# Row table filled in pieces, preparation reordered, five units gathered early, attention's drain spread by one step

## The chip, the cores and the metric

The kernel runs on one core of one Trainium2 chip. The metric is the device time of one execution in microseconds (us). The core has five engines that run their own instruction streams and meet by semaphores: PE (matmuls; its weight loads are shown as PEld), DVE and ACT (elementwise), POOL (GpSimd, which here issues every indirect DMA) and SP (which issues most of the direct DMAs). A row whose engine ends in q (SPq, ACTq) is the issue of a DMA.

## The reference

There are 50000 nodes with 128 features in `x` and 25000 edges (`src`, `dst`, sorted by `dst`, and 64 features each). Two residual blocks follow each other:

```
for l in 0..2:                               # block 1, GIN
    agg = segment_sum(h[src], dst)           # sum over the edges that end in a node
    z   = (1 + eps[l]) * h + agg
    h   = relu(z @ W1[l] + b1[l]) @ W2[l] + b2[l]
x = layernorm(x + concat(x, h1, h2, h3) @ Wf + bf)

Q = x[src] @ Wq + bq;  K = x[dst] @ Wk + bk;  V = x[dst] @ Wv + bv     # block 2, 8 heads of 16
scores = (Q * K).sum per head / 4 + edge_attr @ Wb + bb
alpha  = softmax of scores over the edges with the same dst
x = layernorm(x + segment_sum(alpha * V, dst) @ Wo + bo)
```

## The kernel before

A node with no incoming edge needs no neighbour, so the whole chain of block 1 and the second norm can be computed for it densely. The nodes that do have edges get a second row in the tables: rows N.. of `y1_table`, `y2_table`, `x1_table` hold one row per edge, of which the last edge of each `dst` carries the right value. The kernel runs five stages; each is a block, and between two blocks all engines meet at a barrier.

1. `prepare` (L164 to L425). SP copies the edge lists to DRAM and loads them as index rows (L248, L250); ACT issues 19 weight loads (L284), all on the semaphore `w_in`, for all of which PE and DVE wait (L333, L369). PE forms the weight products, DVE the index columns. POOL first makes `own` with one iota (L288): for each of the 50000 nodes its own number, 16 times, 3.2 MB, which SP stores into `row_of_node` (L243). SP ends with the store of attention's constants (L258) and waits for it and for the table.
2. `nodes_and_first_layer` (L433 to L924), the dense stage, in 49 steps. A step takes two tiles of 512 nodes through three layers (PE, ACT), both norms (DVE), and two tiles of 256 edges through the first layer. POOL issues in its own order, written out by hand: `gather(i)` takes 8 indirect gathers of 128 rows (L887, L891) and waits for PE's turn of the step before (`te_done`); between two of them stand 8 others. In the first half these are `put_slots` (L898): they scatter the row numbers of the edges that count over the table `row_of_node`, and so must come after the table's own numbers. In the second half they are `find_rows` (L907): they look up in the table the row of each edge's source.
3. and 4. `edge_layer` for layers 1 and 2, each 98 units of 256 edges. POOL gathers the unit's 2 x 128 rows into one of four buffers (L1049) and may be at most four units ahead of PE's `turn` (L1062).
5. `attention`, again 98 units, from the last edge to the first. The unit n's stages are spread over the steps of a software pipeline, `straight(UNITS, [(stage, lag), ...])`: at step s an engine runs each stage for unit s - lag, in the order of the list. LAG is 22. The softmax goes in batches of 14 units. The first half of a unit is gather (-2), turn (0), project (1), scores (2). The output half begins at LAG: `weights_and_values` (PE, L1466, L1468, into the one PSUM bank `sv`), `take_values` (ACT, L1506), `weigh` (DVE, L1657), `out_rows` (PE, L1476, L1478), then the norm on DVE and ACT, and POOL's `scatter` (L1394) at LAG + 5. After the last gather 29 units are still to be scattered; this is called the drain below.

Of the kernel before, what the change touches and what calls it, by code (L numbers as in the profile page):

```python
# [6 lines left out]
I32 = mybir.dt.int32  # L7
# [9 lines left out]
H = 8  # L17
# [11 lines left out]
RING = 4  # L29
LAST_NODE = N - NT  # L30
# [4 lines left out]
WORDS = 16  # L35
LN_EPS = 1e-5
# [50 lines left out]
def lay_out(nc, ctx):  # L87
# [49 lines left out]
    m.slots = sb("slots", [P, EP])  # L137
    return m
# [24 lines left out]
def prepare(nc, m, a):  # L163

    with ExitStack() as ctx:
# [12 lines left out]
        own = sb("own", [125, N // 125, WORDS], I32)  # L178
# [21 lines left out]
        owned = sem("owned")  # L200
        lists = sem("lists")
        own_out = sem("own_out")
# [5 lines left out]
        idx_done = sem("idx_done")  # L208
        w_in = sem("w_in")
# [19 lines left out]
        def _(sp):  # L229
# [23 lines left out]
            sp.wait_ge(att_made, 3)  # L253
# [5 lines left out]
            sp.wait_ge(own_out, 16)  # L259
            sp.wait_ge(att_out, 16)  # L260

        loads = [
            (m.W1_0[:, :], a["W1"][0]), (W1[:, 0, :], a["W1"][1]), (W1[:, 1, :], a["W1"][2]),
            (W2[:, :, :], a["W2"].rearrange("l k n -> k l n")),
            (Wf[:, :, :], a["Wf"].rearrange("(l k) n -> k l n", k=P)),
            (m.Wq[:, :], a["Wq"]), (m.Wk[:, :], a["Wk"]), (m.Wv[:, :], a["Wv"]), (m.Wo[:, :], a["Wo"]),
            (m.b1[:, :], a["b1"].rearrange("l k -> k l")),
            (b2[:, :], a["b2"].rearrange("l k -> k l")),
# [8 lines left out]
        ]  # L277
        W_DMAS = len(loads)
# [52 lines left out]
        def _(pe):  # L331
            pe.wait_ge(id_made, 2)
            pe.wait_ge(w_in, 16 * W_DMAS)  # L333
# [3 lines left out]

            pe.wait_ge(floats, 4)
            for q in range(4):
                nc.tensor.transpose(pT[q][:, 0:P], rows_f[:, q, 0, :], m.ident[:, :])  # L340
                last = nc.tensor.transpose(pT[q][:, P:TILES], rows_f[0:LO, q, 1, :], m.ident[0:LO, 0:LO])
                last.then_inc(turned, 1)
# [8 lines left out]

            pe.wait_ge(cols_ready, 4)
            nc.tensor.matmul(pT[0][:, 0:P], W2T[:, 2, :], Wf[:, 3, :], start=True, stop=True)
            nc.tensor.matmul(pT[2][:, 0:1], W1[:, 0, :], b2[:, 0:1], start=True, stop=True)
            nc.tensor.matmul(pT[2][:, 1:2], W1[:, 1, :], b2[:, 1:2], start=True, stop=True)
# [3 lines left out]
            last.then_inc(products, 1)  # L359

        @block.vector
        def _(dve):
# [6 lines left out]
            dve.wait_ge(w_in, 16 * W_DMAS)  # L369
# [4 lines left out]
            nc.vector.tensor_copy(m.bo[:, :, :], bo1[:, :].unsqueeze(1).to_broadcast([P, NR, P])  # L374
                                  ).then_inc(consts, 1)
            dve.wait_ge(att_clear, 1)
            nc.vector.tensor_copy(att[0:ED, C_BIAS + (BG - 1) * H:C_BIAS + BG * H],
                                  Wb1[:, 0:1].to_broadcast([ED, H])).then_inc(att_made, 1)
            nc.vector.tensor_scalar(m.scale[:, :], m.scale[:, :], 1.0, None, ALU.add).then_inc(small, 1)
# [3 lines left out]
            dve.wait_ge(id_made, 2)  # L383
            nc.vector.tensor_tensor(m.W0f[:, :], Wf[:, 0, :], m.ident[:, :], ALU.add).then_inc(consts, 1)
            dve.wait_ge(index_in, 128)
            for q in range(4):
                nc.vector.tensor_copy(rows_f[:, q, 0, :], rows_i[:, q, 0, :])
                nc.vector.tensor_copy(rows_f[0:LO, q, 1, :], rows_i[0:LO, q, 1, :]).then_inc(floats, 1)
            for q in range(4):
                dve.wait_ge(turned, q + 1)  # L390
                nc.vector.tensor_copy(cols[:, q, :], pT[q][:, 0:TILES]).then_inc(cols_ready, 1)
            dve.wait_ge(cols_ready, 4)
# [12 lines left out]
            dve.wait_ge(products, 2)  # L405
            nc.vector.tensor_copy(m.MG1[:, :], pG[:, 0:2 * P]).then_inc(prod_out, 1)
            nc.vector.tensor_copy(m.MG2[:, :], pG[:, 2 * P:4 * P]).then_inc(prod_out, 1)
# [11 lines left out]

            dve.wait_ge(picks, 3)  # L420
            by_head = att[0:BP, C_SEL:C_SEL + BG * P].rearrange("p (k h d) -> p h k d", k=BG, h=H)
            nc.vector.tensor_copy(att[0:BP, C_HEAD:C_HEAD + H], by_head[:, :, 0, 0]).then_inc(att_made, 1)
            dve.wait_ge(att_made, 2)
            nc.vector.tensor_reduce(out=att[0:BP, C_HEAD:C_HEAD + H], in_=by_head[:, :, :, 0],
                                    axis=mybir.AxisListType.X, op=ALU.add).then_inc(att_made, 1)  # L425

def node_rows(t, start):  # L430

# [780 lines left out]
def attention(nc, m, a, out):  # L1212


    with ExitStack() as ctx:
# [189 lines left out]
        def _(pe):  # L1405
# [22 lines left out]
            def scores(n, q):  # L1428
# [4 lines left out]
                if n % BG == 0:  # L1433
                    reuse(pe, sc_ready, b - 1)
# [292 lines left out]
```

## Time and profile before

| | |
|---|---|
| median of 3 runs | 2192.46 us (2186.35 to 2199.11) |
| profiled execution | 2188.06 us, of it 2186.4 us span |
| busy: PE / PEld | 1849.5 us (85%) / 1541.7 us (71%) |
| busy: POOL / DVE / ACT | 1576.4 us (72%) / 1505.6 us (69%) / 1205.2 us (55%) |
| mean granted TensorE clock | 0.922 |

The stages begin at 0, 52.9, 1084.9, about 1352 and 1627 us. The shares are averages over stages with different limits, so each stage is read by itself. The trace rows have start, duration, engine, line, operation, output<-input, shapes, count, and in brackets how long the engine had been idle before and what ended it. POOL's indirect DMAs are about 0.95 us long with 0.30 us between them; that gap is the engine's own ("issue"). A PEclk of 1.00 is 2.4 GHz, 0.50 is 1.2 GHz.

### The profile page before, as it was taken

The numbers are of one execution on the slowest core, as the hardware profiler recorded it, in microseconds if no ns is written. First come the engines' busy times: TensorE is split into PE (matmuls) and PEld (weight loads), VectorE is DVE, ScalarE is ACT, GpSimd is POOL, SyncE is SP. The second block draws the span as 40 slices with busy tenths as digits, with TensorE's granted clock in tenths as the row PEclk, the third lists the DMA queues.
The fourth block names the chain that finished last, engine by engine and source line by source line (L and its number), as shares of the span: only waits on it lengthen the run. The fifth ranks groups of instructions, "written<-read, shape, count | busy, mean of one in ns | idle before, by whom it ended". The sixth has DMA issues, their size and how long they took to land. (4 is left out here: it accounts for less than half of the span.)

```text
span 2186.4 us, 45767 instructions
## 1 busy us (share of the span) xinstructions
PE 1849.5 (85%) x11647; PEld 1541.7 (71%) x11647; DVE 1505.6 (69%) x5481; ACT 1205.2 (55%) x2859; POOL 1576.4 (72%) x1586
## 2 busy tenths in 40 slices
PE   1999999999999999999576665777759988888874
PEld 1899999999999999999554443555546766666653
DVE  2477777777777777777667775999975656655653
ACT  0556556556556556556366664677754545555443
POOL 2777777777777777777477775777757677777755
PEclk9999999999999999999899998555559999999998
DMA  3555656656655655655467775555553222222200
GB/s 114 162 187 187 207 187 190 207 186 192 203 179 190 206 178 193 205 176 196 137 176 204 206 202 161 145 146 149 146 137 80 55 61 61 61 61 58 54 23 11
DMA packets 347747, 321.22 MB, mean 147 GB/s; under 512 B 79871, under 2 KB 259970, under 8 KB 347268
## 3 DMA queue, kind: packets, MB, share of 16 engines
q1 hardware_dynamic: 293684, 244.75, 34.6%
q0 software_dynamic: 50176, 74.55, 14.0%
q10 hardware_dynamic: 3808, 1.06, 0.2%
q8 instruction: 27, 0.44, 0.1%
q14 instruction: 52, 0.42, 0.1%
HBM read 138.65 MB, written 186.04 MB: 149 GB/s over the span
## 5 line engine op out<-in xcount | busy, mean ns | idle before, releaser
L1049 POOL DMA_INDIRECT gs_l<-y_table,src_row x392 | 394.5, 1006 | 152.9 <-issue 86.2
L1394 POOL DMA_INDIRECT out_dram<-fin_at,final_to x196 | 199.2, 1016 | 90.2 <-issue 51.8
L887 POOL DMA_INDIRECT gs<-in_x_dram,src_idx x196 | 189.7, 968 | 99.5 <-issue 58.8
L1062 PE MATMUL pt_l<-ident,gs_l 128*128 128x128 f32 x392 | 109.1, 371 | 176.1 <-DMA gs_l<-y_table,src_row 176.1
L1384 POOL DMA_INDIRECT gs_at<-x_table,src_row x196 | 198.6, 1013 | 76.9 <-issue 54.6
L907 POOL DMA_INDIRECT src_row<-row_of_node,src_word x196 | 197.7, 1009 | 59.7 <-issue 59.7
L898 POOL DMA_INDIRECT row_of_node<-slot_row,slot_to x196 | 194.6, 993 | 59.8 <-issue 59.5
L891 POOL DMA_INDIRECT gd<-in_x_dram,dst_idx x196 | 188.2, 960 | 59.7 <-issue 59.7
L1062 PEld LDWEIGHTS pt_l<-ident,gs_l 128*128 128x128 f32 x392 | 48.6, 171 | 250.3 <-issue 124.2
L616 PE MATMUL yb<-MG,r 128*128 128x128 f32 x1568 | 191.0, 275 | 0.0
L616 PEld LDWEIGHTS yb<-MG,r 128*128 128x128 f32 x1568 | 186.6, 192 | 2.5
L853 DVE TENSOR_TENSOR u<-ob,cf 128x512 f32<-128x512 f32 x98 | 67.3, 686 | 174.2 <-PE ob L637 164.1
L709 ACT ACTIVATE xT<-chain 128x512 f32<-128x512 f32 x98 | 58.5, 597 | 216.1 <-PE ob L637 156.3
L814 DVE BATCH_NORM_STATS2 stats<-u 128x6 f32<-128x128 f32 x784 | 171.0, 280 | 6.8
L1141 DVE TENSOR_TENSOR_SCAN agg_l<-same,agg_l,msg_l 128x256 f32<-128x256 f32 (+1 forms) x196 | 146.6, 748 | 41.1 <-ACT msg_l L1098 34.1
L1506 ACT ACTIVATE v_at<-sv_at,bqkv 128x256 f32<-128x256 f32 x98 | 46.5, 475 | 201.3 <-PE sv_at L1468 201.3
L1098 ACT ACTIVATE msg_l<-pt_l,c 128x256 f32<-128x256 f32 x196 | 91.3, 466 | 117.6 <-PE pt_l L1062 117.5
L713 ACT ACTIVATE r<-chain,beta,scale 128x512 f32<-128x512 f32 x196 | 151.8, 774 | 0.3 <-PE chain L624 0.3
L636 PE MATMUL ob<-MG,r 128*128 128x128 f32 x784 | 151.6, 275 | 0.0
L637 PE MATMUL ob<-G,r 128*128 128x128 f32 x784 | 151.6, 275 | 0.0
L635 PE MATMUL ob<-MG,r 128*128 128x128 f32 x784 | 151.6, 275 | 0.0
L634 PE MATMUL ob<-W0f,xT 128*128 128x128 f32 x784 | 151.5, 275 | 0.0
(210 smaller groups left out, 5404.3 us busy)
## 6 DMA issues: line engine op xcount, KB each, us to landing
x_in<-in_x_dram SPq DMA_DIRECT2D x98, 256.0 KB
y_table<-y1s SPq DMA_DIRECT2D x98, 256.0 KB
y_table<-y2s SPq DMA_DIRECT2D x98, 256.0 KB
x_table<-x1s SPq DMA_DIRECT2D x98, 256.0 KB, 2.1
out_dram<-fins SPq DMA_DIRECT2D x98, 256.0 KB, 3.1
skip_in_l<-skip_rows SPq DMA_DIRECT2D x196, 128.0 KB
dst_wide<-dst_list SPq DMA_DIRECT2D x49, 256.5 KB
y_table<-rows_s SPq DMA_DIRECT2D x98, 128.0 KB
```

The lines of the kernel that those rows point to most:

```text
L616: last = nc.tensor.matmul(yb[h][:, j * P:(j + 1) * P], src[h][:, j * P:(j + 1) * P], w, start=True, stop=True)
L635: nc.tensor.matmul(ob[:, j, :], r1[h][:, cut], m.MG1[:, P:2 * P], start=False, stop=False)
L713: nc.scalar.activation(dst[h][:, :], chain[h][:, :], ACT.Relu, bias=bias, scale=scale).then_inc(ready[h], 1)
L814: nc.vector.bn_stats(stats[h][:, n, j, :], src[h][:, j, :]).then_inc(stats_ready[n][h], 1)
L887: nc.gpsimd.indirect_dma_start(out=gs[h][:, j, :], out_offset=None, in_=a["x"], in_offset=bass.IndirectOffsetOnAxis(ap=m.src_idx[:, col:co ...
L891: nc.gpsimd.indirect_dma_start(out=gd[h][:, j, :], out_offset=None, in_=a["x"], in_offset=bass.IndirectOffsetOnAxis(ap=m.dst_idx[:, col:co ...
L898: nc.gpsimd.indirect_dma_start(out=m.row_of_node.rearrange("(n w) o -> n (w o)", w=WORDS), in_=m.slot_row[:, col:col + WORDS], in_offset=None,
L907: nc.gpsimd.indirect_dma_start(out=m.src_row[:, col:col + 1], out_offset=None, in_=m.row_of_node, in_offset=bass.IndirectOffsetOnAxis(ap=m ...
L1049: nc.gpsimd.indirect_dma_start(out=gs[q][:, j, :], out_offset=None, in_=src_table, in_offset=bass.IndirectOffsetOnAxis(ap=m.src_row[:, col ...
L1062: last = nc.tensor.transpose(pt[q % 2][:, j * P:(j + 1) * P], gs[q][:, j, :], m.ident[:, :])
L1384: nc.gpsimd.indirect_dma_start(out=gs[q][:, j, :], out_offset=None, in_=m.x1_table, in_offset=bass.IndirectOffsetOnAxis(ap=m.src_row[:, co ...
L1394: nc.gpsimd.indirect_dma_start(out=out, in_=fin[q][:, j, :], in_offset=None, out_offset=bass.IndirectOffsetOnAxis(ap=m.final_to[:, col:col ...
```

## The change

- Preparation: the iota and the store of `own` leave it. The weight loads are split: five first (W2, Wf, W1, b2; `w_first`), fourteen after them (`w_in`). PE and DVE do the weight products before the index columns, and wait for `w_in` only where its tensors are read.
- Dense stage: `row_of_node` gets its own numbers here, in 10 chunks of 125 x 640 numbers, by an iota on POOL (`own_rows`) into two buffers and a store by SP. Chunks 0 and 1 come after `gather(0)`, chunks 2 to 9 after `gather(1)`; a chunk waits for the store of the chunk two before it, and `put_slots(0)` for all stores. SP's ten stores stand ahead of `store(0)`.
- End of the dense stage: POOL waits for the stores of `y1_table` and `skip_rows`, takes the gathers of layer 1's first five units into buffers of their own and waits for them. Layer 1's POOL starts with unit 5.
- PE's code of both edge layers is written out (`straight`) where it was a loop (`pipeline`).
- Attention: `out_rows` and all after it move one step later; `sv` gets two banks, `scores` gives one up; DVE waits for the constants at their first use.

```diff
@@ prepare, SP
-            sp.wait_ge(owned, 1)
-            sp.dma_start(m.row_of_node.rearrange("(p n) c -> p (n c)", p=125),
-                         own.rearrange("p n c -> p (n c)")).then_inc(own_out, 16)
...
-            sp.wait_ge(own_out, 16)
             sp.wait_ge(att_out, 16)
@@ prepare, ACT
+                for dst, src in first_loads:
+                    act.dma_start(dst, src).then_inc(w_first, 16)
                 for dst, src in loads:
                     act.dma_start(dst, src).then_inc(w_in, 16)
@@ prepare, POOL
-            nc.gpsimd.iota(own[:, :, :], pattern=[[1, N // 125], [0, WORDS]], base=0, channel_multiplier=N // 125
-                           ).then_inc(owned, 1)
@@ prepare, PE and DVE
-            pe.wait_ge(w_in, 16 * W_DMAS)
+            pe.wait_ge(w_first, 16 * FIRST_DMAS)
...
-            dve.wait_ge(w_in, 16 * W_DMAS)
+            dve.wait_ge(w_first, 16 * FIRST_DMAS)
@@ nodes_and_first_layer, SP
             load(0)
             load(1)
+            chunks = m.row_of_node.rearrange("(p c k) o -> c p (k o)", p=125, c=OWN)
+            for c in range(OWN):
+                sp.wait_ge(own_made, c + 1)
+                sp.dma_start(chunks[c], own[c % 2].rearrange("p n w -> p (n w)")).then_inc(own_stored[c % 2], 16)
             store(0)
@@ nodes_and_first_layer, POOL
+            def own_rows(c):
+                if c >= 2:
+                    pool.wait_ge(own_stored[c % 2], 16 * (c // 2))
+                nc.gpsimd.iota(own[c % 2][:, :, :], pattern=[[1, N // 125 // OWN], [0, WORDS]],
+                               base=c * (N // 125 // OWN), channel_multiplier=N // 125).then_inc(own_made, 1)
             gather(0)
+            own_rows(0)
+            own_rows(1)
             for i in range(half):
                 gather(i + 1)
+                if i == 0:
+                    for c in range(2, OWN):
+                        own_rows(c)
+                    for h in range(2):
+                        pool.wait_ge(own_stored[h], 16 * (OWN // 2))
                 put_slots(2 * i)
                 put_slots(2 * i + 1)
...
             pool.wait_ge(rows_found, 16 * TILES)
+            for h in range(2):
+                pool.wait_ge(y1_stored[h], 16 * STEPS)
+                pool.wait_ge(rows_stored[h], 32 * STEPS)
+            for col in range(EARLY * ER):
+                nc.gpsimd.indirect_dma_start(
+                    out=m.early[col // ER][:, col % ER, :], out_offset=None, in_=m.y1_table,
+                    in_offset=bass.IndirectOffsetOnAxis(ap=m.src_row[:, col:col + 1], axis=0),
+                ).then_inc(early_in, 16)
+            pool.wait_ge(early_in, 16 * EARLY * ER)
@@ edge_layer (early is 5 in layer 1, 0 in layer 2)
-            straight(UNITS, [(gather, 0)])
+            for n in range(early, UNITS):
+                gather(n, n % RING)
...
-            pipeline(pe, UNITS, [(turn, 0), (products, 2)] + [(turn_back, 5)] * final)
+            straight(UNITS, [(turn, 0), (products, 2)] + [(turn_back, 5)] * final)
@@ attention
-            straight(UNITS, [(scatter, LAG + 5), (gather, -2)])
+            straight(UNITS, [(scatter, LAG + 6), (gather, -2)])
...
             def weights_and_values(n, q):
-                reuse(pe, va_ready, n)
-                nc.tensor.matmul(sv[:, ET:2 * ET], m.Wv[:, :], edges_of(n), start=True, stop=True)
+                reuse(pe, va_ready, n - 1)
+                nc.tensor.matmul(sv[q % 2][:, ET:2 * ET], m.Wv[:, :], edges_of(n), start=True, stop=True)
...
-            straight(UNITS, [(turn, 0), (project, 1), (out_rows, LAG + 1), (scores, 2), (at_end(tops_up), 4),
+            straight(UNITS, [(turn, 0), (project, 1), (out_rows, LAG + 2), (scores, 2), (at_end(tops_up), 4),
```

POOL at the start of the dense stage, before. The rows begin with the second half of `gather(0)`, then `gather(1)`; `te_done0` and `te_done1` are PE's turns of step 0:

```order
L887 DMA gs<-in_x_dram,src_idx 128x128
L891 DMA gd<-in_x_dram,dst_idx 128x128
L887 DMA gs<-in_x_dram,src_idx 128x128 [waits nodes_te_done0]
L891 DMA gd<-in_x_dram,dst_idx 128x128
L887 DMA gs<-in_x_dram,src_idx 128x128
L891 DMA gd<-in_x_dram,dst_idx 128x128
L887 DMA gs<-in_x_dram,src_idx 128x128 [waits nodes_te_done1]
L891 DMA gd<-in_x_dram,dst_idx 128x128
L887 DMA gs<-in_x_dram,src_idx 128x128
L891 DMA gd<-in_x_dram,dst_idx 128x128
L898 DMA row_of_node<-slot_row,slot_to 50000x16 x8
```

The same place of the change, from the end of `gather(1)` on:

```order
L894 DMA gs<-in_x_dram,src_idx 128x128
L898 DMA gd<-in_x_dram,dst_idx 128x128
L923 IOTA own 125x640 [waits nodes_own_stored0]
L923 IOTA own 125x640 [waits nodes_own_stored1]
L923 IOTA own 125x640 [waits nodes_own_stored0]
L923 IOTA own 125x640 [waits nodes_own_stored1]
L923 IOTA own 125x640 [waits nodes_own_stored0]
L923 IOTA own 125x640 [waits nodes_own_stored1]
L923 IOTA own 125x640 [waits nodes_own_stored0]
L923 IOTA own 125x640 [waits nodes_own_stored1]
L905 DMA row_of_node<-slot_row,slot_to 50000x16 [waits nodes_own_stored1,nodes_own_stored0]
L905 DMA row_of_node<-slot_row,slot_to 50000x16 x7
```

Eight iotas, each behind a wait for a store, stand between `gather(1)` and the first `put_slots`; two more stand after `gather(0)`, without a wait.

PE in attention's drain, before, two units (`va_at0` is what DVE weighed for the even units, `va_at1` for the odd):

```order
L1466 MATMUL sv_at<-slots,Wv 128x256 [waits nodes_v_ready0]
L1468 MATMUL sv_at<-al_at0,consts_at 128x256 [waits nodes_x1_ready1]
L1476 MATMUL rows_at<-ident,slots 128x128 [waits nodes_v_ready0,nodes_fin_ready0]
L1478 MATMUL rows_at<-Wo,va_at1 128x128
L1476 MATMUL rows_at<-ident,slots 128x128
L1478 MATMUL rows_at<-Wo,va_at1 128x128
L1466 MATMUL sv_at<-slots,Wv 128x256 [waits nodes_v_ready0]
L1468 MATMUL sv_at<-al_at0,consts_at 128x256 [waits nodes_x1_ready1]
```

and of the change:

```order
L1502 MATMUL sv1_at<-slots,Wv 128x256 [waits nodes_v_ready0]
L1504 MATMUL sv1_at<-al_at0,consts_at 128x256 [waits nodes_x1_ready1]
L1512 MATMUL rows_at<-ident,slots 128x128 [waits nodes_v_ready0,nodes_fin_ready0]
L1514 MATMUL rows_at<-Wo,va_at0 128x128
L1512 MATMUL rows_at<-ident,slots 128x128
L1514 MATMUL rows_at<-Wo,va_at0 128x128
L1502 MATMUL sv0_at<-slots,Wv 128x256 [waits nodes_v_ready0]
L1504 MATMUL sv0_at<-al_at0,consts_at 128x256 [waits nodes_x1_ready1]
```

(The names of semaphores are those under which the slots were first used: v_ready0 counts `va_ready` here.) Before, the product of `va_at1` follows the `sv` of the same odd unit; now between a unit's `sv` and its product stands the `sv` of the next one, in the other bank.

## Rows read from the trace of the kernel before

**Rows 1.** Windows of 200, 120, 255 us: busy PE, PEld, DVE, ACT, POOL; PEclk, DMA share, GB/s.

```profile
800.00:1000.00 200.00, 200.00 (x1520) 182.96 (x1519) 149.03 (x596) 117.88 (x237) 152.74 (x156) 1.00 0.58 190
1200.00:1320.00 120.00, 80.56 (x371) 57.09 (x369) 87.45 (x186) 75.70 (x187) 91.66 (x94) 1.00 0.72 203
1345.00:1600.00 255.00, 179.96 (x724) 135.56 (x723) 226.48 (x890) 172.23 (x449) 191.21 (x188) 0.55 0.55 142
```

**Rows 2.** Timeline of the preparation: start us, us, engine, line, operation.

```profile
0.93 6.78 POOL L288 IOTA own<- 125x6400 int32 x1 [0.40 <-POOLq L1716]
...
7.74 0.25 SPq L243 DMA_DIRECT2D row_of_node<-own  x1
...
15.38 1.48 ACTq L284 DMA_DIRECT2D bb<-in_L_gnn_bb_dram  x1
...
36.02 0.29 DVE L370 COPY WW<-W 128x256 f32<-128x256 f32 x1 [32.19 <-DMA bb<-in_L_gnn_bb_dram]
...
47.46 0.34 SPq L258 DMA_DIRECT2D att_consts<-att  x1
52.88 0.83 SPq L538 DMA_DIRECT2D x_in<-in_x_dram  x2
```

**Rows 3.** Windows inside the preparation, columns as in rows 1.

```profile
24.00:28.00 4.00, 0.00 (x0) 0.00 (x0) 0.00 (x0) 0.00 (x0) 0.00 (x0) 1.00 0.30 130
...
48.00:52.00 4.00, 0.00 (x0) 0.00 (x0) 0.00 (x0) 0.00 (x0) 0.00 (x0) 0.50 0.73 302
```

**Rows 4.** DMA issues: count, KB each, median us to landing.

```profile
x_table<-x1s SPq DMA_DIRECT2D x98, 256.0 KB, 2.1
```

**Rows 5.** Timeline of the dense stage: POOL's gathers and PE's turns of them.

```profile
84.22 0.99 POOL L887 DMA_INDIRECT gs<-in_x_dram,src_idx  x1 [0.30 <-issue]
...
85.93 1.07 ACT L719 ACTIVATE y1s<-yb 128x512 f32<-128x512 f32 x2
...
107.60 0.38 PE L647 MATMUL e<-ident,gs 128*128 128x128 f32 x2
...
566.40 0.99 POOL L887 DMA_INDIRECT gs<-in_x_dram,src_idx  x1 [1.38 <-DMA row_of_node<-slot_row,slot_to]
...
1047.62 0.95 POOL L891 DMA_INDIRECT gd<-in_x_dram,dst_idx  x1 [0.30 <-issue]
...
1052.36 0.38 PE L647 MATMUL e<-ident,gs 128*128 128x128 f32 x2
```

**Rows 6.** Timeline: a long lookup of POOL and what DVE does there.

```profile
1056.34 0.68 DVE L840 TENSOR_TENSOR u<-x1s,bo 128x512 f32<-128x512 f32 x1
...
1056.38 1.47 POOL L907 DMA_INDIRECT src_row<-row_of_node,src_word  x1 [0.30 <-issue]
```

**Rows 7.** Timeline from the end of the dense stage to the end of layer 1's gathers.

```profile
1070.71 0.50 SPq L560 DMA_DIRECT2D skip_rows<-rows_s  x1
...
1084.91 0.95 POOL L1049 DMA_INDIRECT gs_l<-y_table,src_row  x1 [20.80 <-POOLq L147]
...
1089.09 0.69 PE L1062 MATMUL pt_l<-ident,gs_l 128*128 128x128 f32 x2 [21.46 <-DMA gs_l<-y_table,src_row]
...
1337.40 1.10 POOL L1049 DMA_INDIRECT gs_l<-y_table,src_row  x1 [0.30 <-issue]
```

**Rows 8.** Timeline of attention on POOL: first scatter, last gather, last scatter.

```profile
1711.40 1.01 POOL L1394 DMA_INDIRECT out_dram<-fin_at,final_to  x1 [7.90 <-ACT fin_at L1532]
...
2077.77 0.97 POOL L1384 DMA_INDIRECT gs_at<-x_table,src_row  x1 [0.30 <-issue]
...
2175.43 0.98 POOL L1394 DMA_INDIRECT out_dram<-fin_at,final_to  x1 [0.30 <-issue]
```

**Rows 9.** Timeline of attention's drain: two units on PE, and POOL.

```profile
2134.34 0.46 PE L1476 MATMUL rows_at<-ident,slots 128*128 128x128 f32 x2 [1.12 <-DVE va_at L1657]
...
2137.45 0.46 PE L1476 MATMUL rows_at<-ident,slots 128*128 128x128 f32 x2 [1.11 <-DVE va_at L1657]
...
2138.41 0.98 POOL L1394 DMA_INDIRECT out_dram<-fin_at,final_to  x1 [0.85 <-ACT fin_at L1532]
```

More of the change, by code:

```diff
@@ L137, in lay_out @@
     m.slots = sb("slots", [P, EP])
+    m.early = [sb(f"early{n}", [P, ER, P]) for n in range(EARLY)]
     return m
@@ L336, in _ @@
             last.then_inc(w2_turned, 1)
[L338 to L342, printed above, removed]
             pe.wait_ge(w2T_ready, 1)
@@ L350, in _ @@
             last.then_inc(products, 1)
[L352 to L355, printed above, removed]
             for l in range(LAYERS):
@@ L359, in _ @@
             last.then_inc(products, 1)
+            pe.wait_ge(floats, 4)
+            for q in range(4):
+                nc.tensor.transpose(pT[q][:, 0:P], rows_f[:, q, 0, :], m.ident[:, :])
+                last = nc.tensor.transpose(pT[q][:, P:TILES], rows_f[0:LO, q, 1, :], m.ident[0:LO, 0:LO])
+                last.then_inc(turned, 1)
+            pe.wait_ge(cols_ready, 4)
+            nc.tensor.matmul(pT[0][:, 0:P], W2T[:, 2, :], Wf[:, 3, :], start=True, stop=True)
+            nc.tensor.matmul(pT[2][:, 0:1], W1[:, 0, :], b2[:, 0:1], start=True, stop=True)
+            nc.tensor.matmul(pT[2][:, 1:2], W1[:, 1, :], b2[:, 1:2], start=True, stop=True
+                             ).then_inc(products, 1)
         @block.vector
@@ L388, in _ @@
                 nc.vector.tensor_copy(rows_f[0:LO, q, 1, :], rows_i[0:LO, q, 1, :]).then_inc(floats, 1)
+            dve.wait_ge(products, 2)
+            nc.vector.tensor_copy(m.MG1[:, :], pG[:, 0:2 * P]).then_inc(prod_out, 1)
+            nc.vector.tensor_copy(m.MG2[:, :], pG[:, 2 * P:4 * P]).then_inc(prod_out, 1)
             for q in range(4):
@@ L469, in nodes_and_first_layer @@
         dst_wide = sb("dst_wide", [P, 2 * ET + 1], I32)
+        own = sb2("own", [125, N // 125 // OWN, WORDS], I32)
         gs = sb2("gs", [P, ER, P])
@@ L968, in edge_layer @@
     src_table = m.y2_table if final else m.y1_table
+    early = 0 if final else EARLY
     with ExitStack() as ctx:
@@ L1058, in turn @@
             def turn(n, q):
-                pe.wait_ge(gathered[q], 32 * use(n, q))
+                from_early = n < early
+                if not from_early:
+                    pe.wait_ge(gathered[q], 32 * (use(n, q) - len(range(q, early, RING))))
                 reuse(pe, msg_ready, n - 1)
+                rows_in = m.early[n] if from_early else gs[q]
                 for j in range(ER):
-                    last = nc.tensor.transpose(pt[q % 2][:, j * P:(j + 1) * P], gs[q][:, j, :], m.ident[:, :])
+                    last = nc.tensor.transpose(pt[q % 2][:, j * P:(j + 1) * P], rows_in[:, j, :], m.ident[:, :])
                 last.then_inc(t_done, 1)
@@ L1264, in attention @@
         qk = [bank(f"qk{q}", [P, 512]) for q in range(2)]
-        batch_scores = [bank(f"scores{q}", [P, 512]) for q in range(2)]
-        sv = bank("sv", [P, 512])
+        batch_scores = bank("scores", [P, 512])
+        sv = [bank(f"sv{q}", [P, 512]) for q in range(2)]
         rows = bank("rows", [P, 512])
@@ L1464, in weights_and_values @@
                 b, k = n // BG, group_of(n)
-                reuse(pe, va_ready, n)
-                nc.tensor.matmul(sv[:, ET:2 * ET], m.Wv[:, :], edges_of(n), start=True, stop=True)
+                reuse(pe, va_ready, n - 1)
+                nc.tensor.matmul(sv[q % 2][:, ET:2 * ET], m.Wv[:, :], edges_of(n), start=True, stop=True)
                 pe.wait_ge(al_ready, b + 1)
-                nc.tensor.matmul(sv[:, 0:ET], pick[:, k, :], al[b % 2][:, :], start=True, stop=True
+                nc.tensor.matmul(sv[q % 2][:, 0:ET], pick[:, k, :], al[b % 2][:, :], start=True, stop=True
                                  ).then_inc(sv_done, 1)
```

71 lines of the change are left out of this document (37 added, 34 removed).

## The prediction

> **What bounds the kernel now.** I read the windows first, stage by stage, then the timeline at each border between stages, then who waits for whom. In the dense stage PE has no idle time at the full clock [rows 1]; its 46 steps between the two turns at 107.60 and 1052.36 take 20.54 us each [rows 5]. But POOL is nearly as full. A step issues 16 indirect DMAs, each 0.95 to 1 us long with 0.30 us behind it: 20.0 to 20.4 us. The reader should look at its lead: the last gather of step 48 ends at 1048.57, and PE turns it at 1052.36 [rows 5]. A gather is usable about 2.0 us after it ends (the second of layer 1 ends at 1084.91 + 1.25 + 0.94 = 1087.1, PE starts at 1089.09 [rows 7]), so only 1.8 us are to spare. The edge layers go at POOL's rate: 196 gathers from 1084.91 to 1338.50 are 1.294 us each [rows 7], while PE is busy for two thirds [rows 1]. Attention goes at POOL's rate while it gathers and scatters: 69 steps from 1711.40 to 2079.04, 5.33 us each [rows 8]. In the drain it does not: 29 units from there to 2176.4 are 3.36 us each, where two scatters need 2 x (0.98 + 0.30) = 2.56. PE starts `out_rows` every 3.11 us and waits 1.12 for DVE's `va`, and POOL waits for `fin` [rows 9]. The preparation is one long wait: the 19 weight loads were issued by 16.86, yet DVE gets the last at 36.02, while 3.2 MB of table are stored [rows 2].
>
> **Preparation.** Removed: 6.78 us of iota at the head of POOL, and the store issued at 7.74. While that store ran, the DMAs moved 130 GB/s at a share of 0.30 [rows 3]: 3.2 MB take 24.6 us, which is about the time from 7.99 to the weights' arrival. Without it the last load, still issued by 16.86 at the latest (some issues were slowed, so 14 is possible), lands some 2 us later [rows 4]: 16 to 19. What follows is short. The constants' store was issued at 47.46, and the next stage began at 52.88, 5.4 later [rows 2]. With 0.5 us of DVE ahead of it the dense stage begins at 17.5 + 0.5 + 5.4 = 23.4; DVE's own rest (index columns, `cf`, `beta`, some 5 us) is beside the store. Saved: 29.4 us; bounds 26 (weights at 20.5) and 32.
>
> **Dense stage.** Added on POOL: 10 iotas of 640 numbers. One of 6400 took 6.78 us [rows 2]; a tenth is 0.7, I take 0.75. Two after `gather(0)` cost 1.6 with gaps. The other eight wait for stores. A chunk is 0.32 MB; at the 130 GB/s of the same tensor it takes 2.5 us, at the 302 GB/s of the constants' store 1.1 [rows 3]; a 256 KB store lands after 2.1 in all [rows 4], so some 1.3 are latency. I take 130 GB/s: also now the table's partitions are 125. From issue to landing 4.0, and a round of iota, issue and landing 4.9. Four rounds and the last iota make 20.3; the transfers alone of eight chunks 8 x 2.5 + 1.3 = 21. I take 21 (17 by the faster rate, 26 if each landing takes 5.5). So POOL is 22.6 us late at `gather(2)`. Queued behind: every `put_slots` and gather, and PE waits for these. Its lead absorbs 1.8. POOL also lost ground before: from 84.22 to 566.40 are 482.2 us against 23 x 20.54 = 472.4 [rows 5]; 5.2 of the 9.8 are four extra `put_slots` and 1.4 the wait there, so 3.2 were lost by collisions, which a POOL that runs later may or may not lose again; I take half. The stage grows by 22.6 - 1.8 - 1.6 = 19.2 us. Bounds: 12 (floor of 20.3 us per step in the first half) and 26.
>
> Such a collision: a lookup that starts 0.04 us behind DVE's `tensor_tensor` with both inputs in SBUF takes 1.47 instead of 0.94 [rows 6]. The Trainium skill (SBUF — State Buffer, Who interferes with whom) says that such an instruction contends with GpSimd's reads alone and that it is 2-port modes that stop descriptor generation. By it the 0.5 us would not be DVE's, and POOL would lose its 0.5 in each step wherever it stands; by the row it depends on the phase.
>
> For the table's store the nearest rows differ twofold, 130 and 302 GB/s [rows 3]. The Trainium skill (DMA: Bandwidth & Descriptors, Why a DMA increments its semaphore by 16 and not by 1) lets the number of DMA engines be the largest up to 16 that divides the outer size: 5 for 125 partitions, 16 for 128. The share of 0.30 agrees (5 of 16 is 0.31); by it the chunks keep the slow rate, by the other the stage would grow by 15.
>
> SP's ten stores stand ahead of `store(0)`, so the first y1 tile is stored only when chunk 9 is issued, about 16.5 us after `gather(1)`, near 92 on the old clock, and lands near 95. ACT's copy of step 1, at 85.93 [rows 5], waits for it: PE stands 10 us (7 to 13). This lies beside POOL's delay, not on top: `gather(2)` of the change is usable at 118.8 against 107.60, 11 us late.
>
> **Entry of layer 1.** The last store for which POOL now waits is issued at 1070.71 [rows 7], landed by 1073.2. Ten gathers end at 1085.7, usable at 1087.7, so layer 1 begins near 1088.9 instead of 1084.9: 4.0 later. PE turns at once; POOL waits for two turns and starts unit 5 at about 1090.9. 186 gathers at 1.294 are 240.7: the end is 1331.6 against 1338.5. Saved 6.9 (3 to 9). PE's unrolled code executes the same instructions, and PE is not the bound: 0, from -3 to +3.
>
> **Attention.** The first scatter comes one step later, between 0 and 5.33 us; I take 4. 68 steps with both instead of 69: -5.3. The drain has 30 units. A unit's `sv` no longer waits for the unit before: the loop over PE, ACT and DVE now spans two units, and 3.11 us hold for two. Then PE's own work is the next bound, 3.11 - 1.12 = 2.0 us, and POOL's 2.56 decides. 30 x 2.56 = 76.8, and 4 for the long softmax steps of the last batch, against 97.4: -16.6. Together -17.9 (bounds -22 and 0). The one `scores` bank makes PE wait for ACT's copy once in 14 units, and both are late behind POOL there: 0 (up to +3). DVE's later wait for the constants: 0, the first turn waits for a gather.
>
> **Sum.** -29.4 + 19.2 - 6.9 - 17.9 = -35.0 us against 2188.1 of the profiled execution: 2153.1. The median of the runs is 4.4 above that one, so I say 2158.
>
> **Rivals.**
> - POOL catches up. If no collisions come back, the stage grows by 12, and the time is 2151. For it: PE's step is 20.54 and POOL's floor 20.0 in the second half. Against: the repeating 1.47. 0.09.
> - The drain keeps its length, because PE's clock falls to 1.2 GHz there or the last batch's softmax decides: 2158 + 18 = 2176. For it: 3.36 per unit on average where 3.11 is the rule. Against: nothing in the two-unit loop is near 5. 0.14.
> - The table's fill is dearer: landings of 8 us make rounds of 9, the stage grows by 36: 2174. For it: stores share engines with loads. Against: SP and POOL have nothing else under way then. 0.08. With the rival above it is 2192, no change: 0.03.
> - Slower: layer 1 stays at 1.2 GHz. PE's 80.56 us of 120 [rows 1] would be 161, so layer 1's 253.6 us grow by a third, 86 us: 2244. It decides when the clock is still at 1.2 GHz once the five early units are used up, since PE then waits for gathers as in layer 2, where it stayed at 0.55 [rows 1]. Against: PE has products back to back at the start, as before. 0.05.
> - The forecast as summed: 0.61, its own range 2146 to 2170.
>
> **How the numbers follow.** A measurement of this kernel can tell about 0.5% (11 us) from no change. Faster: the forecast, the first three rivals with nearly all of theirs, 0.88. Same: 0.03 and the upper edges of the two at 2174 and 2176, 0.07. Slower: 0.05. The range 2140 to 2180 leaves out the slow clock, the double miss and a little on each side.
>
> **What would show it.** First dense DMA near 23; `own` stores 2.4 to 3 us apart; POOL's first `put_slots` 21 us after `gather(1)`, PE waiting for gathers at steps 1 and 2 and at 25, and the stage 19 us longer; layer 1's gathers over 7 us earlier relative to the stage's end; scatters in the drain 1.28 us apart with no waits for `fin`. The prediction is wrong if the dense stage starts after 30, if PE waits in each dense step, or if the drain's units stay at 3.1 us.

## The result and the profile after

The changed kernel takes 2179.47 us (median of 14 runs, 2169.98 to 2185.07), the kernel before 2193.13 (14 runs). The ratio is 0.9941, 95% interval 0.9925 to 0.9957: 13 us faster, where 35 were forecast. The time lies inside the range, at its upper edge; the size of the change was wrong. The profiled execution has a span of 2180.9 us against 2186.4, so the two traces differ by 5.5, less than the medians do: the runs of one kernel spread over 13 to 15 us. The accounts below go by the traces, the verdicts by the ratios.

Windows of the changed kernel, columns as in [rows 1]. Layer 1 looks as before. The dense stage has PE at 99.7% in this stretch, where it had no idle time:

```profile
800.00:1000.00 200.00, 199.35 (x1498) 180.21 (x1497) 145.09 (x580) 116.51 (x231) 153.06 (x154) 1.00 0.60 195
1200.00:1320.00 120.00, 79.38 (x370) 56.81 (x369) 85.91 (x185) 74.72 (x185) 91.85 (x93) 1.00 0.74 202
```

Timeline of the changed kernel, preparation (answers to [rows 2]). DVE passes its wait for the last load at 16.64 instead of 36.02; the constants' store still needs 5.25 us to the next stage:

```profile
16.64 0.15 DVE L395 COPY att<-Wb 64x8 f32<-64x8 f32 x1
...
16.82 0.33 SPq L255 DMA_DIRECT2D att_consts<-att  x1
22.07 0.83 SPq L541 DMA_DIRECT2D x_in<-in_x_dram  x2
```

Timeline of the changed kernel, POOL between `gather(1)` and the first `put_slots`, with PE's stall beside it and its wait when POOL comes out of the first half (the last row answers to 566.40 of [rows 5]):

```profile
43.25 0.94 POOL L898 DMA_INDIRECT gd<-in_x_dram,dst_idx  x1 [0.30 <-issue]
44.19 1.55 POOL L923 IOTA own<- 125x640 int32 x2
50.09 0.79 POOL L923 IOTA own<- 125x640 int32 x1 [4.35 <-DMA row_of_node<-own]
...
55.77 0.79 POOL L923 IOTA own<- 125x640 int32 x1 [2.36 <-DMA row_of_node<-own]
...
61.45 0.79 POOL L923 IOTA own<- 125x640 int32 x1 [2.19 <-DMA row_of_node<-own]
64.02 0.79 POOL L923 IOTA own<- 125x640 int32 x1 [1.78 <-DMA row_of_node<-own]
71.22 1.02 POOL L905 DMA_INDIRECT row_of_node<-slot_row,slot_to  x1 [6.41 <-DMA row_of_node<-own]
...
33.62 31.46 SPq L584 DMA_DIRECT2D row_of_node<-own  x10
...
71.72 0.69 PE L631 MATMUL chain<-ident,y1s 128*128 128x128 f32 x2 [17.12 <-ACT y1s L726]
...
575.12 0.44 PE L654 MATMUL e<-ident,gs 128*128 128x128 f32 x2 [3.41 <-DMA gd<-in_x_dram,dst_idx]
```

The fill takes 27.0 us (44.19 to 71.22). A pair of chunks takes 5.68 (50.09 to 55.77 to 61.45), and the last landing costs 6.41. PE's stall is followed by a slow stretch: from 72 to 76 us its granted clock is 0.50 (1.2 GHz) with PE busy for 3.91 of the 4 us, and from 80 to 84 it is 1.00.

Timeline of the changed kernel, end of the dense stage (answers to [rows 7]). POOL starts the early gathers when `skip_rows` has landed and ends them at 1094.46. Every engine then stands until 1103.97:

```profile
1082.26 0.95 POOL L953 DMA_INDIRECT early<-y_table,src_row  x1 [9.70 <-DMA skip_rows<-rows_s]
...
1093.52 0.94 POOL L953 DMA_INDIRECT early<-y_table,src_row  x1 [0.30 <-issue]
1103.97 1.92 SPq L1058 DMA_DIRECT2D skip_in_l<-skip_rows  x4
...
1105.37 0.94 POOL L1081 DMA_INDIRECT gs_l<-y_table,src_row  x1 [10.91 <-PE pt_l L1098]
```

Timeline of the changed kernel, drain (answers to [rows 9]). Scatters are 1.29 us apart without a wait, and PE waits for `u`, not for `va`:

```profile
2139.05 0.98 POOL L1430 DMA_INDIRECT out_dram<-fin_at,final_to  x1 [0.30 <-ACT fin_at L1568]
2140.34 0.98 POOL L1430 DMA_INDIRECT out_dram<-fin_at,final_to  x1 [0.30 <-issue]
...
2142.36 0.49 PE L1512 MATMUL rows_at<-ident,slots 128*128 128x128 f32 x2 [0.53 <-DVE u_at L1699]
```

Stage by stage, measured in both traces from the same rows:

| stretch | before | after | difference | forecast |
|---|---|---|---|---|
| start to the dense stage | 52.88 | 22.07 | -30.8 | -29.4 |
| dense stage to the second transpose of PE's turn of step 48 | 999.6 | 1038.8 | +39.2 | +19.2 |
| from there to layer 1's start | 31.9 | 43.2 | +11.3 | +4.0 |
| layer 1, start to last gather | 253.0 | 243.5 | -9.5 | -10.9 |
| to attention's first gather | 290.0 | 290.7 | +0.6 | 0 |
| attention, first gather to last scatter | 548.0 | 531.7 | -16.3 | -17.9 |

(The forecast of -10.9 for layer 1 is the 6.9 saved and the 4.0 by which it was to begin later.) The sum is -5.5. 27 of the 29 us that are missing lie in two rows: the dense stage and its end.

### The profile page after: what moved, and what is told of

It is laid out like the page before. It is cut to its first block and busy times, and to the rows that moved or that the text cites. A ratio compares the mean times of both kernels' runs of the same rounds, so it can differ in the third digit from the quotient of the medians.

```text
span 2180.9 us, 45594 instructions
## 1 busy us (share of the span) xinstructions
PE 1857.2 (85%) x11647; PEld 1547.8 (71%) x11647; DVE 1506.0 (69%) x5480; ACT 1207.3 (55%) x2859; POOL 1588.3 (73%) x1595
## 5 line engine op out<-in xcount | busy, mean ns | idle before, releaser
L1081 POOL DMA_INDIRECT gs_l<-y_table,src_row x382 | 386.7, 1012 | 140.0 <-issue 91.5
L905 POOL DMA_INDIRECT row_of_node<-slot_row,slot_to x196 | 202.3, 1032 | 65.8 <-issue 59.4
L914 POOL DMA_INDIRECT src_row<-row_of_node,src_word x196 | 203.8, 1040 | 59.8 <-issue 59.8
L1098 PE MATMUL pt_l<-ident,gs_l 128*128 128x128 f32 x382 | 103.6, 363 | 135.7 <-DMA gs_l<-y_table,src_row 132.9
```

Source lines behind the costliest of these rows:

```text
L905: nc.gpsimd.indirect_dma_start(out=m.row_of_node.rearrange("(n w) o -> n (w o)", w=WORDS), in_=m.slot_row[:, col:col + WORDS], in_offset=None,
L914: nc.gpsimd.indirect_dma_start(out=m.src_row[:, col:col + 1], out_offset=None, in_=m.row_of_node, in_offset=bass.IndirectOffsetOnAxis(ap=m ...
L1081: nc.gpsimd.indirect_dma_start(out=gs[q][:, j, :], out_offset=None, in_=src_table, in_offset=bass.IndirectOffsetOnAxis(ap=m.src_row[:, col ...
L1098: last = nc.tensor.transpose(pt[q % 2][:, j * P:(j + 1) * P], rows_in[:, j, :], m.ident[:, :])
```

## The experiments

**Attention's part alone, and the rest alone.** The first kernel takes `attention` from the change and all else from the kernel before; the other is the reverse.

> The kernel before with attention's part of the change alone. If the two banks of sv and the later out_rows are what shortened the drain, the drain's units take 2.57 us on average outside the softmax steps instead of 3.11, attention from its first gather to the last scatter is 16 us shorter, and the time is 16 to 18 us below the kernel before (near 2176). Rival: the drain gained because attention began at another phase of the other parts; then the units stay near 3.1 us and the time is within 5 us of the kernel before.

Measured: 2167.84 us, ratio 0.9907 (0.9882 to 0.9933), 21 us below the kernel before, where 16 to 18 were expected. Attention takes 528.7 us in the trace against 548.0.

> The kernel before with every part of the change but attention's. From the traces: dense stage begun 30.8 us earlier, 39.2 longer, its end and layer 1 together 1.8 longer: 10 us above the kernel before (range 5 to 13). Rival: the parts pay for themselves and attention's part is worth less beside them than alone (it gave 21 us alone, the whole change 14): then within 3 us of the kernel before.

Measured: 2191.43 us, ratio 1.0022 (1.0009 to 1.0035), 5 us slower than the kernel before by medians, at the lower edge of the expected 5 to 13. Its trace is that of its slowest run (2200.16) and shows the parts as expected (dense stage begun at 22.4, 1040.6 us long, layer 1 begun 43.0 after PE's turn). So the change's whole gain is attention's, and the rest lost a little. 30 us were won in the preparation and given back.

**What shortened the drain.** The same kernel as the first one, with one bank of `sv`:

```diff
-        sv = [bank(f"sv{q}", [P, 512]) for q in range(2)]
+        sv = [bank("sv", [P, 512])] * 2
...
-                reuse(pe, va_ready, n - 1)
+                reuse(pe, va_ready, n)
```

> Attention's part alone on the kernel before, as in the run that gave 21 us, but sv in one bank again (a unit's products for sv wait until DVE has weighed the unit before); out_rows and all behind it stay one step later. If the second bank is what shortened the drain, its units take 3.1 us again (30 units x 0.3 to 0.5: 10 to 16 us more than with two banks) and the time is within 8 us of the kernel before. Rival: taking out_rows one step later is what did it; then the units stay at 2.6 and the time stays 20 us below.

Measured: 2169.41 us, ratio 0.9923 (0.9908 to 0.9937); attention 529.1 us against 528.7 with two banks. The rival holds: the second bank gives nothing that can be measured beside the later `out_rows`. (Two banks with `out_rows` at its old place were not run, and the one `scores` bank and DVE's later wait for the constants are in both kernels.) Timeline of PE with one bank in the drain:

```profile
2130.39 0.60 PE L1466 MATMUL sv_at<-slots,Wv 128*128 128x256 f32 x2
2130.83 0.60 PE L1468 MATMUL sv_at<-al_at,consts_at 112*128 112x256 f32 x2
2131.55 0.49 PE L1476 MATMUL rows_at<-ident,slots 128*128 128x128 f32 x2
...
2132.55 0.60 PE L1466 MATMUL sv_at<-slots,Wv 128*128 128x256 f32 x2
...
2133.84 0.49 PE L1476 MATMUL rows_at<-ident,slots 128*128 128x128 f32 x2 [0.26 <-DVE u_at L1663]
```

[rows 9], read another way, give the reason. Before, a unit is a round of three things in series: `out_rows` on PE, the two products for `sv`, and 1.12 us until DVE has `va`. The whole is 3.11. `out_rows(n)` needs `va(n)` and stands ahead of `sv(n+1)` on PE. One step later it works on a `va` that has long been there, and its part (1.0 us: 2131.55 to 2132.55) goes beside the 1.12. The round is then 2.16 here (2130.39 to 2132.55), under POOL's 2.56 with one bank too. This chain is read from the rows; the run shows that one bank is enough.

**No early gathers.** `EARLY = 0` in the changed kernel, and POOL's waits and gathers at the stage's end taken out.

> The changed kernel without the five early units (layer 1's POOL starts with unit 0, nothing is gathered at the end of the dense stage); PE's code of the edge layers stays written out. In the change layer 1 began 43.2 us after PE's turn of step 48, before it was 31.9. If it is the ten gathers at the end of POOL's work that cost this (12.2 us of gathers and then 9.5 us from the last one's end to the next stage), layer 1 begins 32 us after that turn again, its gathers take the 253 us of before, and the time is 0 to 4 us below the changed kernel. Rival: PE's written-out code has to be fetched at the stage's start; then layer 1 begins 38 us or more after that turn, and the time is 4 to 6 us above the changed kernel.

Measured: 2172.45 us, ratio 0.9919 (0.9888 to 0.995), against 0.9941 (0.9925 to 0.9957) with them: not told apart. In the trace layer 1 begins 31.96 us after PE's turn and takes 254.6. So PE's written-out code costs nothing at the stage's start (31.9 before), and the ten gathers cost 11.2 us there to save 11.1 in layer 1.

**Who waits for the early gathers.** PE in layer 1 instead of POOL; the semaphore lives over the stage's end.

```diff
-            pool.wait_ge(early_in, 16 * EARLY * ER)
...
+                if n == 0 and early:
+                    pe.wait_ge(m.early_in, 16 * EARLY * ER)
```

> The changed kernel, but POOL no longer waits for the ten early gathers before the stage ends; PE waits for them at its first turn of layer 1. In the change the next stage began 9.6 us after the last of them had ended on POOL, where a gather is usable 2 us after its end. If the stage's end waits for the gathers' landing, layer 1 now begins 1.5 to 3 us after POOL's last gather, 6 to 8 us earlier, and the time falls by as much (near 2172). Rival: a stage that ends right behind an indirect DMA of POOL pays for it whoever waits (POOL has to empty before the barrier, as after the last scatter, which ends 10 us before the span does); then layer 1 begins 7.5 us or more after the last gather and the time changes by less than 3 us.

Measured: 2172.73 us, ratio 0.9925 (0.9895 to 0.9954), not told apart from the change. Timeline of this kernel:

```profile
1094.87 0.94 POOL L954 DMA_INDIRECT early<-y_table,src_row  x1 [0.30 <-issue]
1103.55 0.90 SPq L1058 DMA_DIRECT2D skip_in_l<-skip_rows  x2
```

From POOL's end (1095.81) to the next stage are 7.7 us, with nobody waiting for the landing; with the wait 9.5. The wait is 1.8 of it, the rest is paid whoever waits. The rival holds. The two versions below with this late wait have 7.7 as well; behind ten gathers with POOL's wait the other traces have 9.4 to 9.5. It is not SP's work that ends the stage here: in the kernel before, where no DMA of POOL stands at the end, the next stage begins 3.9 us after the issue of SP's last store. Timeline of SP in the kernel before:

```profile
1080.36 0.43 SPq L573 DMA_DIRECT2D out_dram<-fins  x1
1084.24 0.90 SPq L1026 DMA_DIRECT2D skip_in_l<-skip_rows  x2
```

**One early unit.** On the version with the table filled in the preparation (below), `EARLY = 1`:

> The version with the table filled in the preparation (2144), with one early unit (two gathers) instead of five, waited for by POOL as in the change. If a stage that ends behind an indirect DMA of POOL pays a fixed time, layer 1 again begins 9.6 us after the last early gather has ended, that is 33 us after PE's turn of step 48 instead of 42.9, and layer 1 takes 8 us more than with five; the total stays within 3 us. Rival: the 9.6 us come from ten landings queued behind each other; then layer 1 begins 2.5 to 6 us after the last gather, limited by the stage's other stores.

Measured: 2139.89 us, ratio 0.9787 (0.9773 to 0.9802). Timeline of this kernel:

```profile
1048.41 0.95 POOL L948 DMA_INDIRECT early<-y_table,src_row  x1 [0.30 <-issue]
...
1053.44 0.43 SPq L587 DMA_DIRECT2D out_dram<-fins  x1
...
1058.16 0.90 SPq L1053 DMA_DIRECT2D skip_in_l<-skip_rows  x2
```

8.8 us behind two gathers against 9.5 behind ten. That fits a fixed time better than a queue of landings, but does not show it: SP's last store, issued at 1053.44, would by the 3.9 us above end the stage at 1057.3 without any early gather, and the stage ends only 0.8 later. What POOL does in this time no row shows.

**Chunks over 128 partitions.** The changed kernel with a table of 50048 nodes, so that a chunk is 128 x 640 instead of 125 x 640 numbers:

```diff
-    m.row_of_node = nc.dram_tensor("row_of_node", (N * WORDS, 1), I32).ap()
+    m.row_of_node = nc.dram_tensor("row_of_node", (NP * WORDS, 1), I32).ap()
...
-        own = sb2("own", [125, N // 125 // OWN, WORDS], I32)
+        own = sb2("own", [P, 40, WORDS], I32)
```

> The changed kernel with the ten chunks laid over 128 partitions of a table padded to 50048 nodes (9 chunks of 128 x 640 numbers, one of 128 x 496) instead of 125 partitions; order and waits are the same. If the stores' rate is set by how many DMA engines share a store, a pair of chunks lands in 4 to 5 us instead of 5.6, the last landing is well under 6 us, the time from the end of gather(1) to the first put_slots falls from 27.0 us to 14 to 18, and the kernel is 9 to 13 us below the changed kernel. Rival: latency and the semaphores' way are the larger part, or the stores wait for the other DMAs; then the fill takes 24 to 27 us still and the time changes by less than 3.

Measured: 2158.79 us, ratio 0.9869 (0.983 to 0.9908): faster than the change, and by a little more than expected. Timeline of POOL in this kernel:

```profile
43.96 1.54 POOL L927 IOTA own<- 128x640 int32 x2
47.02 1.61 POOL L927 IOTA own<- 128x640 int32 x2 [1.52 <-DMA row_of_node<-own]
50.08 1.59 POOL L927 IOTA own<- 128x640 int32 x2 [1.44 <-DMA row_of_node<-own]
...
58.14 1.06 POOL L909 DMA_INDIRECT row_of_node<-slot_row,slot_to  x1 [3.07 <-DMA row_of_node<-own]
```

A pair takes 3.06 us instead of 5.68, and the fill 14.2 (43.96 to 58.14) instead of 27.0. In the changed kernel the DMAs were busy 0.32 while chunks were stored, the first window; here 0.50 with pauses between the stores, the second kernel's window (last two columns: DMA share, GB/s):

```profile
52.00:64.00 12.00, 2.60 (x21) 2.19 (x19) 5.05 (x18) 2.99 (x6) 3.23 (x4) 0.72 0.32 112
```

```profile
47.00:55.00 8.00, 7.31 (x53) 5.88 (x52) 2.52 (x10) 4.19 (x7) 4.63 (x6) 1.00 0.50 191
```

The Trainium skill (DMA: Bandwidth & Descriptors, Why a DMA increments its semaphore by 16 and not by 1) has a transfer spread over the largest number of engines up to 16 that divides its outer size: 5 for 125, 16 for 128. The traces agree: three more partitions gave 13 us of fill. The dense stage is 21.9 us shorter (1016.9), more than the fill gave; the rest is POOL's pace behind it.

**POOL's pace.** From `gather(2)` to `gather(48)` POOL needs 954.6 us before (84.22 to 1038.85) and 965.7 in the change (81.59 to 1047.27), with the same instructions. The ends of these stretches (the start of the first is in [rows 5]) and groups of POOL's instructions (busy us, mean ns, then the idle time before them): `put_slots` in the first half, then lookups in the second half of the dense stage, first before, then in the change:

```profile
1038.85 0.95 POOL L887 DMA_INDIRECT gs<-in_x_dram,src_idx  x1 [0.30 <-issue]
```

```profile
81.59 0.99 POOL L894 DMA_INDIRECT gs<-in_x_dram,src_idx  x1 [0.30 <-issue]
...
1047.27 0.95 POOL L894 DMA_INDIRECT gs<-in_x_dram,src_idx  x1 [0.30 <-issue]
```

```profile
L898 POOL DMA_INDIRECT row_of_node<-slot_row,slot_to x188 | 186.7, 993 | 57.3 <-issue 57.0 <-PE e L649 0.3
```

```profile
L905 POOL DMA_INDIRECT row_of_node<-slot_row,slot_to x188 | 194.3, 1034 | 57.3 <-issue 57.3
```

```profile
L907 POOL DMA_INDIRECT src_row<-row_of_node,src_word x176 | 177.8, 1010 | 53.6 <-issue 53.6
```

```profile
L914 POOL DMA_INDIRECT src_row<-row_of_node,src_word x176 | 183.9, 1045 | 53.7 <-issue 53.7
```

POOL stands no longer than before, but its scatters and lookups are stretched further. The size of this loss varies: the same stretch of the dense stage takes 960.9 us in the trace without early gathers, 967.6 in the one with the late wait and 967.3 in the one without attention's part, so 6 to 13 us are lost against the kernel before.

The loss does not begin at once. To `gather(11)` POOL wins 2.4 us in the change (81.59 to 267.53, 185.9 us; before 84.22 to 272.56, 188.3), and from there to `gather(48)` it loses 13.4. Up to then PE is held back by something else: its turn of step 2 comes 19.0 us late (71.0 after the stage's start for 52.0), by its stall and the slow clock behind it, and it waits for POOL for the first time at 302.84. PE's turns of step 2 before and in the change, and that first wait:

```profile
104.84 0.38 PE L647 MATMUL e<-ident,gs 128*128 128x128 f32 x2
```

```profile
93.06 0.38 PE L654 MATMUL e<-ident,gs 128*128 128x128 f32 x2
...
302.84 0.44 PE L654 MATMUL e<-ident,gs 128*128 128x128 f32 x2 [1.22 <-DMA gd<-in_x_dram,dst_idx]
```

From there the two are late together, up to the 39.2.

To test the suspect of [rows 6], the next kernel is the changed one with `x1s + bo` replaced by `x1s + 0.0`; bo is left out of the nodes' second norm.

```diff
-                    nc.vector.tensor_tensor(u[h][:, :, :], x1s[h][:, :, :], m.bo[:, :, :], ALU.add
+                    nc.vector.tensor_scalar(u[h][:, :, :], x1s[h][:, :, :], 0.0, None, ALU.add
```

> The changed kernel with the add of bo in the dense stage (two tensor_tensor of 128x512 per step with both inputs in SBUF) replaced by the add of the constant 0 to one input (tensor_scalar); this leaves bo out of the nodes' second norm. If that tensor_tensor is what stretches one of POOL's DMAs per step from 0.95 to 1.47, these stretches go, POOL's step in the second half falls from 20.8 to 20.3 us, under PE's 20.54, PE's waits there go, the dense stage is 8 to 14 us shorter than in the change and the time is 2166 to 2172. Rival: the one-input form holds POOL back at least as much (by a rule of the notes on SBUF it is two-port forms that do, and the two-input form does not); then a DMA of POOL is stretched at the new instruction too, and the dense stage is as long or longer.

Measured: 2164.19 us, ratio 0.9914 (0.9894 to 0.9933; the change had 0.9941, with an interval that overlaps). By the trace the dense stage is 14.3 us shorter than in the change (1024.5), `gather(2)` to `gather(48)` takes 951.5 us, less than in any of the four traces above, and PE has no idle time in the stretch shown of the second half. The group of lookups and then a window of this kernel:

```profile
L914 POOL DMA_INDIRECT src_row<-row_of_node,src_word x176 | 177.7, 1010 | 53.6 <-issue 53.6
```

```profile
585.00:1025.00 440.00, 440.00 (x3340) 402.44 (x3339) 312.48 (x1299) 254.93 (x513) 335.43 (x344) 1.00 0.60 194
```

Half of the expectation failed: the stretches did not go. The long ones did, as no lookup takes over 1.21 us now where 22 steps before had one of 1.41 to 1.47 each, but the mean is the 1010 ns of before, spread over more, smaller ones. Before, here and in the kernel with chunks over 128 partitions PE has no idle time from step 26 on and POOL's step is 20.53 to 20.55 us, without one wait for PE: its stretches add up to just what keeps it in step with PE, which DVE follows. Where PE waits for POOL, as in the change, DVE follows POOL, and the step is 20.82. That DVE's instruction has to do with the stretches is shown by the long ones, which went with it. Whether by its second input from SBUF or by its length (0.41 us for 0.67) is open, and the falling into step is read from the rows, not tested.

**The table in the preparation again, without a wait.** `own` lies in the part of `slots` that ACT writes last, over 128 partitions; two stores go out behind SP's index loads, and POOL waits for them ahead of `put_slots(0)`. The dense stage has no chunks.

```diff
+    m.own = m.slots[:, EP - PER * WORDS:EP].bitcast(I32).rearrange("p (n w) -> p n w", w=WORDS)
...
                 if i == 0:
-                    for c in range(2, OWN):
-                        own_rows(c)
-                    for h in range(2):
-                        pool.wait_ge(own_stored[h], 16 * (OWN // 2))
+                    pool.wait_ge(m.own_out, 16 * len(OWN_CUTS))
```

> The changed kernel with the table filled in two halves from 128 partitions in the preparation, out of memory that is free until late in the dense stage, and with nobody waiting for it before the first put_slots. If POOL's delay by the fill is what cost the change 39 us in the dense stage, PE runs without a wait at 20.54 us a step as before, the dense stage is 39 us shorter than in the change, the preparation 0 to 5 us longer, and the time is 2140 to 2147. Rival 1: POOL is slowed to 20.9 us a step wherever it stands; then PE waits in the second half again, only 28 us come back, and the time is near 2152. Rival 2: the store beside the weight loads brings the long preparation back; then the dense stage begins after 40 and the time is over 2158.

Measured: 2144.02 us, ratio 0.9796 (0.9767 to 0.9825), 45 us below the kernel before. Timeline and then two windows of this kernel, the first while the table is stored: POOL does not stand ahead of `put_slots`, PE is full, and the dense stage takes 999.8 us (999.6 before).

```profile
26.07 0.82 SPq L552 DMA_DIRECT2D x_in<-in_x_dram  x2
...
47.33 1.02 POOL L912 DMA_INDIRECT row_of_node<-slot_row,slot_to  x1 [0.30 <-issue]
```

```profile
12.00:20.00 8.00, 4.71 (x24) 3.88 (x22) 3.76 (x16) 0.00 (x0) 3.29 (x9) 0.94 0.87 362
...
560.00:1010.00 450.00, 450.00 (x3421) 412.35 (x3420) 333.64 (x1335) 262.00 (x526) 343.03 (x352) 1.00 0.58 193
```

Three variants of it. Without early gathers:

> The table filled in the preparation out of free memory (as in the run with 2144) and no early gathers. If the early gathers cost 11 us at the dense stage's end and save 9.5 in layer 1, the time is 1 to 3 us lower than with them, near 2142. Rival: the early gathers' part was worth what the run without them on the changed kernel suggests by its medians (7 us); then it is near 2137.

Measured: 2143.77 us, 0.9811 (0.9795 to 0.9827): no difference. With the early gathers waited for in layer 1:

> The table filled in the preparation, early gathers kept, waited for by PE in layer 1 instead of by POOL before the stage's end. If the landing was what the stage's end waited for, 6 to 8 us less than with the wait: near 2137. Rival: POOL has to empty before the barrier whoever waits; then within 3 us of 2144.

Measured: 2141.56 us, 0.9798 (0.9782 to 0.9814): within 3 us of 2144, the rival. With the late wait too, and the two stores behind the constants' store:

> The version with the table filled in the preparation and the early gathers waited for in layer 1 (2141.6), with the table's two stores issued behind the store of attention's constants instead of ahead of it. If the stores kept the last weight load from landing (20.65 instead of 16.6), the dense stage begins at 22 instead of 26.3, the stores land by 35, before the first put_slots at 43, and the time is 3 to 4 us lower, near 2138. Rival: 3.2 MB beside the first loads and gathers of the dense stage delay them by as much; then within 2 us of 2141.6.

Measured: 2145.49 us, 0.9809 (0.9796 to 0.9821), 4 us above the 2141.56 by medians where 3 to 4 below were expected, with intervals that overlap. The dense stage begins at 23.33 instead of 26.07, but PE starts it 9.5 us after that instead of 2.7: the stores go ahead of the first loads of `x`. First this kernel, then the one of 2144:

```profile
32.84 2.10 PE L616 MATMUL chain<-ident,x_in 128*128 128x128 f32 x8 [14.46 <-DMA x_in<-in_x_dram]
```

```profile
28.75 1.97 PE L615 MATMUL chain<-ident,x_in 128*128 128x128 f32 x8 [11.13 <-DMA x_in<-in_x_dram]
```

The best by its median is the one with one early unit, 2139.89, but all five lie between 2140 and 2146 with intervals that overlap.

## Why the prediction was wrong

- **Preparation: right.** -30.8 against -29.4.
- **The fill: mis-sized.** POOL is 28.2 us late at `gather(2)` (81.59 - 22.07 against 84.22 - 52.88), not 22.6. The 5.6 are in "I take 21", which measured 27.0: a chunk took 2.84 us, not 2.5, and 4.3 of latency stood at the ends, not 1.3. The bound of 26 for it was exceeded by 1. The slow rate of the two was the right one, and PE's stall (17.12, forecast 10 within 7 to 13) did lie beside it: by itself it made PE 19.0 us late, and the stage ends 39.2 late.
- **"A POOL that runs later may or may not lose again; I take half": the step that failed.** POOL was to win 1.6 us and lost 11.0 (965.7 against 954.6; 6 to 13 by the other traces of this stage). It did win 2.4 up to `gather(11)`, and lost 13.4 behind it. Its lead of 1.8 is still there at step 48. I had counted POOL's floor of 20.0 to 20.3 us as a pace that it could keep. The rows showed it at 20.54 without a wait in either half once in step with PE, and no row showed it faster while DVE worked. The dense stage misses by 20.0: 5.6 + 12.6 + 1.8. Of the prediction's two readings of the long lookup, the one by the row fits better: without DVE's two-input add none was over 1.21 us. Why POOL gets slower once PE waits for it stays open.
- **Entry of layer 1: failed.** The sentence that layer 1 begins near 1088.9, 4.0 later, took the stage to end some 3 us after POOL's last gather, once its data were usable. The stage ended 9.5 us behind it, and layer 1 began 11.3 later. The saving in layer 1, -9.5, was nearly as forecast (-10.9). A row of the same kind was there: the last scatter ends at 2176.41 [rows 8] and the span at 2186.4, 10.0 later.
- **Attention: size right, reason wrong.** -16.3 in this trace and -19.3 alone, against -17.9. "A unit's `sv` no longer waits for the unit before" was named as the cause; with one bank the gain is the same. By the rows the cause is the place of `out_rows` in PE's order.
- **PE's written-out code: 0, as forecast** (31.96 to layer 1's start without early gathers, and 290.7 for 290.0 through layer 2). The `scores` bank and the constants' wait were not run by themselves; attention gave 16.3 and 19.3 us with both in it.
- **The rivals.** The dearer fill is nearest, by 2174 for 2179; but less than a third of the dense stage's miss is the fill; the larger part is the pace behind it. POOL did not catch up, the drain was shorter, and layer 1 kept its clock (1.00 in the window above).

## What to carry to other kernels

Moving work out of a stage in which nobody is busy into one in which an engine has 1.8 us to spare costs its whole length, and here a quarter to a half as much again: look for a place where it needs no one to wait (memory that is free until late, a wait ahead of the first use). A loop over engines is shortened by taking the engine's other work out of the path between producer and consumer, and a second buffer only helps where that work is not the longer part; undo each half of such an edit before saying which did it. The last DMA of a stage is not over when its data can be used: price a stage's end from the ends that the trace already has.

## What the runs showed of the hardware

- Behind ten indirect DMAs of POOL at a stage's end the next stage began 7.7 us after the last of them had ended when nobody waited for their data before the stage's end (three traces), and 9.4 to 9.5 us after it with a wait (five). Without such DMAs it began 3.9 us after the issue of SP's last store.
- POOL's indirect DMAs of 0.94 us were stretched, one per step to 1.41 to 1.47 us. A step of 16 took POOL 20.53 to 20.55 us where PE had no idle time, and 20.82 where PE waited for POOL at times; 16 unstretched ones with their gaps would be 20.0.
- The preparation's 3.2 MB ran at 130 GB/s from 125 partitions [rows 3]; with the stores from 128 partitions, beside the loads, the DMAs moved 362 GB/s in a window from 12 to 20 us.
